# A DLRM tower with a cross network: VectorE's share of a group moved one group later, on top of GpSimd's sum

**Profile.** One profiled execution on the slowest core, in us unless ns is written; L12 is line 12 of the kernel. 1 busy time (PEld: TensorE's weight loads), 2 busy tenths in 40 slices (PEclk: granted clock), 3 DMA queues, 4 the chain that ended last, 5 costly groups with the idle time before them and its releaser, 6 DMA issues.

```text
span 1496.6 us, 27659 instructions
## 1 busy us (share of the span) xinstructions
PE 1332.5 (89%) x6200; PEld 1071.3 (72%) x6200; DVE 1184.9 (79%) x2850; ACT 968.5 (65%) x3345; POOL 1036.6 (69%) x852
## 2 busy tenths in 40 slices
PE   0388998999889988999889998899988998899997
PEld 0266776877778767777768777687777777688776
DVE  2169899599977999679986999869997799958872
ACT  1157776577756777568665777657775677657783
POOL 7688787567866688566885778756886668735651
PEclk9999999999999999999999999999999999999999
DMA  6122211021111221113110221112211122101000
GB/s 209 32 61 50 59 44 42 16 54 44 44 46 41 48 52 33 28 42 66 43 46 6 48 61 44 45 27 44 52 34 45 42 56 52 37 10 41 4 1 0
DMA packets 100444, 65.47 MB, mean 44 GB/s; under 512 B 70853, under 2 KB 77133, under 8 KB 99589
## 3 DMA queue, kind: packets, MB, share of 16 engines
q1 hardware_dynamic: 89513, 60.70, 15.3%
q0 software_dynamic: 10752, 2.77, 2.4%
HBM read 14.04 MB, written 2.24 MB: 11 GB/s over the span
## 4 chain that ended last, share of the span: by engine, by line
PE 64%; DVE 17%; issue 13%; POOL 5%; DVEq 1%; DMA 0%; ACT 0%; POOLq 0%
PE y_act L749 23%; PE y_dve L749 15%; PE cin L728 12%; DVE parts L587 7%; PE g_ps L760 5%; PE misc L770 5%; POOL emb L348 4%; DVE parts L602 2%; DVE parts L609 2%; DVE parts L596 2%; PE misc L781 1%; DVE x L616 1%; DVE res L558 1%; DVE x_lo L566 1%; DVEq L89 1%
## 5 line engine op out<-in xcount | busy, mean ns | idle before, releaser
L431 ACT ACTIVATE scaled<-y_act,x_bd 128x128 f32<-128x128 f32 x2560 | 736.5, 387 | 398.2 <-PE y_act L749 381.3
L587 DVE SCALAR_TENSOR_TENSOR parts<-y_dve,x_bd,parts 128x128 f32<-128x128 f32 x1664 | 473.0, 339 | 146.8 <-PE y_dve L749 146.8
L363 POOL TENSOR_TENSOR parts<-parts,scaled 128x512 f32<-128x512 f32 x384 | 508.2, 1323 | 81.7 <-ACT scaled L431 66.2
L348 POOL DMA_INDIRECT emb<-in_tbl,ids_tile x336 | 360.8, 1074 | 72.3 <-issue 36.2
L749 PE MATMUL y_act<-w_hi,x_hi 128*128 128x512 f32 x768 | 387.2, 504 | 16.1 <-issue 8.1
L363 POOL TENSOR_TENSOR parts<-scaled 128x512 f32<-128x512 f32 x128 | 167.4, 1308 | 277.3 <-ACT scaled L431 261.6
L749 PE MATMUL y_act<-w_hi,x_lo 128*128 128x512 f32 x768 | 304.5, 397 | 0.0
L749 PE MATMUL y_act<-w_lo,x_hi 128*128 128x512 f32 x768 | 303.3, 395 | 0.0
L728 PE MATMUL cin<-z,w 117*128 117x256 f32 (+1 forms) x896 | 268.3, 381 | 0.0
L749 PE MATMUL y_dve<-w_hi,x_hi 128*128 128x512 f32 (+1 forms) x512 | 233.0, 455 | 19.7 <-DVE parts L587 19.7
L749 PE MATMUL y_dve<-w_hi,x_lo 128*128 128x512 f32 (+1 forms) x512 | 195.9, 383 | 0.0
(11 more groups left out here) (73 smaller groups left out, 1080.2 us busy)
## 6 DMA issues: line engine op xcount, KB each, us to landing
x_lay<-x_f SPq DMA_DIRECT2D x558, 78.0 KB
emb<-in_tbl,ids_tile POOLq DMA_INDIRECT x336
x_diag<-x_bd SPq DMA_DIRECT2D x256, 9.8 KB
g_sb<-in_w_t SPq DMA_DIRECT2D x1, 2496.0 KB, 14.1
w<-in_w_t SPq DMA_DIRECT2D x1, 2496.0 KB, 20.0
turned<-emb SPq DMA_DIRECT2D x7, 312.0 KB, 5.3
x_f<-turned SPq DMA_DIRECT2D x7, 312.0 KB
x_f<-turned SPq DMA_DIRECT2D x7, 128.0 KB
```

Of the source, the lines that this page charges most:

```text
L348: nc.gpsimd.indirect_dma_start(out=emb[:, f * D:(f + 1) * D], out_offset=None, in_=tables[f], in_offset=bass.IndirectOffsetOnAxis(ap=ids_t ...
L363: nc.gpsimd.tensor_tensor(out_, a, b, ALU.add).then_inc(s_pool, 1)
L431: ins = nc.scalar.activation(to[:, k * H:(k + 1) * H], y_act[(AC * i + m) % ACT_BANKS][:, k * H:(k + 1) * H], ACT.Copy, scale=x_bd[:, i, j ...
L587: ins = nc.vector.scalar_tensor_tensor(out=acc, in0=y, scalar=x, in1=b1_rows[:, :] if n == 0 else acc, op0=ALU.mult, op1=ALU.add)
```

**Timings so far.**

| what | value |
|---|---|
| time, median of 3 (lowest to highest) | 1496.78 us (1495.8 to 1499.98) |
| time of the profiled execution | 1498.4 us |
| its span | 1496.6 us |
| busy over the span: TensorE / VectorE / ScalarE / GpSimd | 1332.5 / 1184.9 / 968.5 / 1036.6 us |
| busy in 920 to 1100 us, 180 us: TensorE / VectorE / ScalarE / GpSimd | 166.92 / 151.80 / 121.81 / 127.35 us |
| busy in 0 to 100 us (start): TensorE / GpSimd | 35.60 / 72.03 us |
| busy in 1460 to 1497 us (end): TensorE | 27.04 us |
| chain of waits that ended last | TensorE 64%, VectorE 17%, issue 13%, GpSimd 5% |
| granted clock of TensorE, 920 to 1100 us | 1.00 |

**Task.**

```python
def _cin_layer(X0, Xi, W, b):
    H = W.shape[0]
    F0_, Fi = (X0.shape[1], Xi.shape[1])
    Wr = W.reshape(H, F0_, Fi)
    return jnp.einsum('hjk,bjd,bkd->bhd', Wr, X0, Xi) + b[None, :, None]
...
e = jnp.stack([tbl_f[ids[:, f]] for f in range(39)], axis=1)      # (1024, 39, 16)
X1 = _cin_layer(e, e, W0, b0); X2 = _cin_layer(e, X1, W1, b1); X3 = _cin_layer(e, X2, W2, b2)
z = concat([X1.sum(2), X2.sum(2), X3.sum(2)], axis=1)
h = relu(concat([z, dense_ctx], 1) @ W_top1 + b_top1)
h = relu(h @ W_top2 + b_top2)
y = h @ W_top3
```

**Change tried.** VectorE's chunks of group i are computed and consumed in the time of group i+1, after GpSimd's sum of group i is whole: VectorE's multiply-adds take GpSimd's four slabs as their accumulators. The split is 20 j (five chunks) for ScalarE and 19 (five chunks, the last with three) for VectorE, where it was 24 and 15. All of ScalarE's chunks now go through GpSimd (four adds a group, as before), with five slots instead of four. The three merges and the last add of two slabs are replaced by one reduction over four slabs and the bias row, which lies between the two sets of slabs. `g_matmul` stands behind the fifth chunk instead of the third; the layers of the tower behind it move by up to one group.

```diff
--- before.py
+++ after.py
@@ -50,24 +50,23 @@
 SPARE = 64
 FJ = F + 1
 JC = 4
-CHUNKS = -(-F // JC)
-DVE_CHUNKS = [1, 4, 6, 9]
-ACT_CHUNKS = [0, 2, 3, 5, 7, 8]
-DC, AC = len(DVE_CHUNKS), len(ACT_CHUNKS)
+AC, DC = 5, 5
+ORDER = [("act", 0), ("act", 1), ("dve", 0), ("act", 2), ("dve", 1),
+         ("act", 3), ("dve", 2), ("act", 4), ("dve", 3), ("dve", 4)]
 ACT_BANKS = 3
-SLOTS = 4
+ACT_BANK = [0, 1, 2, 0, 1]
+ACT_FREE = [-1, 0, -2, 1, 2]
+SLOTS = 5
 STEPS = F - AC * JC
-RING = AC - 1
-POOL_STEPS = RING - 1
-OWN = 2 + JC
-PARTS = OWN + JC
-MERGES = 3
+POOL_STEPS = AC - 1
+B1 = JC
+PARTS = 2 * JC + 1
 PAIR = 2
 PPT = GPT // PAIR
 ZLEAD = 4
 
 L0_PLACES = [(0, 4), (0, 5), (0, 6), (0, 8), (0, 9), (1, 0), (1, 1)]
-X_BD_PLACES = [11, 5]
+X_BD_PLACES = [11, 6]
 X_F_LOADS = [(0, F), (F, 16), (F + 16, WRAP - F - 16)]
 XF = 16 * len(X_F_LOADS)
 
@@ -89,10 +88,14 @@
     eng.wait_ge(sem, t * per_tile + n)
 
 
-def chunk_j(c):
-
-    start = JC * c - (c > DVE_CHUNKS[-1]) * (CHUNKS * JC - F)
-    return range(start, start + JC - (c == DVE_CHUNKS[-1]) * (CHUNKS * JC - F))
+def act_j(m):
+
+    return range(JC * m, JC * m + JC)
+
+
+def dve_j(m):
+
+    return range(JC * (AC + m), min(JC * (AC + m) + JC, F))
 
 
 def dve_steps(n):
...
@@ -145,10 +147,9 @@
 
         w0_two = scaled[0:KR, :, :].rearrange("p s n -> p (s n)")[:, 0:2 * KT * H].rearrange(
             "p (a k h) -> p a k h", a=2, k=KT)
-        parts = sb("parts", [P, 2, PARTS, H])
-
-        spread = parts[0:WRAP, :, :, :].rearrange("f a p h -> f (a p h)")[:, 0:(NA + NB) * KR].rearrange(
-            "f (n r) -> f n r", n=NA + NB)
+        spread = scaled[0:WRAP, :, :].rearrange("f s n -> f (s n)")[
+            :, 2 * KT * H:2 * KT * H + (NA + NB) * KR].rearrange("f (n r) -> f n r", n=NA + NB)
+        parts = sb("parts", [P, PARTS, H])
         x2 = sb("x2", [P, 2, H])
         x_diag = sb("x_diag", [P, 2, QG, GB, FJ])
 
...
@@ -233,6 +233,11 @@
             bank = first_banks[m][0:KR, :].rearrange("r (k n) -> r k n", k=2)
             copy(x_lay[0:KR, 0, 2 * pair:2 * pair + 2, cols], bank).then_inc(written, 1)
 
+        def slabs(i):
+
+            first = i % 2 * (JC + 1)
+            return parts[:, first:first + JC, :]
+
         def tiles(eng, body):
 
...
@@ -364,15 +369,15 @@
 
             def body(t, first, last):
                 for i in range(GPT):
-                    total = parts[:, i % 2, 2:OWN, :].rearrange("p s h -> p (s h)")
+                    total = slabs(i).rearrange("p s h -> p (s h)")
                     if i == GPT - EARLY // 3 and not last:
                         gather_waits(t + 2)
 
                     wait(pool, s_x2, t, GPT, i - 1)
-                    for m in range(1, RING):
+                    for m in range(1, AC):
 
                         wait(pool, s_scaled, t, GPT * AC, AC * i + m + 1)
-                        slot = (RING * i + m) % SLOTS
+                        slot = (AC * i + m) % SLOTS
                         add(t, POOL_STEPS * i + m - 1, total,
                             scaled[:, (slot - 1) % SLOTS, :] if m == 1 else total, scaled[:, slot, :])
                         if m in GATHER_PLACES and not last:
@@ -400,7 +405,7 @@
 
             def x1_high(t, pair):
 
-                wait(act, s_yact, t, GPT * AC, PAIR * AC * (pair - 1))
+                wait(act, s_ydve, t, GPT * DC, PAIR * DC * (pair - 1))
                 wait(act, s_cin0, t, PPT, pair + 1)
                 c = pair % 2 * PAIR * P
                 nc.scalar.activation(x1_hi[:, c:c + PAIR * P], cin0, ACT.Identity, bias=b0_sb[:, 0:1]).then_inc(s_x1hi, 1)
@@ -415,21 +420,15 @@
                                g_ps[:, 0:GB * FJ].rearrange("k (b j) -> k b j", b=GB)).then_inc(s_gc, 1)
 
             def scale(t, i, m):
-                c = ACT_CHUNKS[m]
                 wait(act, s_yact, t, GPT * AC, AC * i + m + 1)
-                if m < RING:
-
-                    q = RING * i + m - SLOTS
-                    n = POOL_STEPS * (q // RING) + max(q % RING - 1, 0) + 1
-                    wait(act, s_pool, t, GPT * POOL_STEPS, n)
-                    to = scaled[:, (RING * i + m) % SLOTS, :]
-                else:
-
-                    wait(act, s_x2, t, GPT, i - 1)
-                    to = parts[:, i % 2, OWN:PARTS, :].rearrange("p s h -> p (s h)")
-                for k, j in enumerate(chunk_j(c)):
+
+                q = AC * i + m - SLOTS
+                n = POOL_STEPS * (q // AC) + max(q % AC - 1, 0) + 1
+                wait(act, s_pool, t, GPT * POOL_STEPS, n)
+                to = scaled[:, (AC * i + m) % SLOTS, :]
+                for k, j in enumerate(act_j(m)):
                     ins = nc.scalar.activation(to[:, k * H:(k + 1) * H],
-                                               y_act[(AC * i + m) % ACT_BANKS][:, k * H:(k + 1) * H], ACT.Copy,
+                                               y_act[ACT_BANK[m]][:, k * H:(k + 1) * H], ACT.Copy,
                                                scale=x_bd[:, i, j:j + 1])
                 ins.then_inc(s_scaled, 1)
 
@@ -473,20 +472,20 @@
                         scale(t, i, m)
                         if m == 1 and i % PAIR == PAIR - 1 and not (last and i + 1 >= GPT):
                             x1_high(t, (i + 1) // PAIR)
-                        if m == 2:
+                        if m == 2 and i == 2 and not first:
+                            res1_copy(t - 1)
+                            res2_copy(t - 1)
+                        if m == 3:
                             if i > 1:
                                 g_copy(t, i - 2)
                             elif not first:
                                 g_copy(t - 1, GPT - 2 + i)
                     if not first:
-                        if i == 1:
-                            res1_copy(t - 1)
-                            res2_copy(t - 1)
-                        if i == 2:
+                        if i == 3:
                             relu1(t - 1)
-                        if i == 3:
+                        if i == 4:
                             relu2(t - 1)
-                        if i == 4:
+                        if i == 5:
                             y_copy(t - 1)
 
             act.wait_ge(s_w1, 16)
...
@@ -570,68 +570,40 @@
             def multiply_add(t, i, m):
 
                 wait(dve, s_ydve, t, GPT * DC, DC * i + m + 1)
+                if m == 0:
+                    if i % (GPT // 2) == 0:
+                        wait(dve, s_xbd, t, 2, 1 + i // (GPT // 2))
+
+                    wait(dve, s_pool, t, GPT * POOL_STEPS, POOL_STEPS * (i + 1))
                 bank = y_dve[(DC * i + m) % 2]
-                for k, j in enumerate(chunk_j(DVE_CHUNKS[m])):
-                    n = JC * m + k
-                    acc = parts[:, i % 2, n % 2, :]
-                    y = bank[:, k * H:(k + 1) * H]
-                    x = x_bd[:, i, j:j + 1]
-
-                    wait(dve, s_steps, t, GPT * STEPS, STEPS * i + n - 1)
-                    if n == 0:
-
-                        wait(dve, s_x2, t, GPT, i - 1)
-                    if n == 1:
-                        ins = nc.vector.tensor_scalar(acc, y, x, None, ALU.mult)
-                    else:
-                        ins = nc.vector.scalar_tensor_tensor(out=acc, in0=y, scalar=x,
-                                                             in1=b1_rows[:, :] if n == 0 else acc,
-                                                             op0=ALU.mult, op1=ALU.add)
-                    ins.then_inc(s_steps, 1)
-
-            def merge_chunks(t, i):
-
-                wait(dve, s_scaled, t, GPT * AC, AC * (i + 1))
-                wait(dve, s_pool, t, GPT * POOL_STEPS, POOL_STEPS * (i + 1))
-                nc.vector.tensor_tensor(parts[:, i % 2, 2:OWN, :], parts[:, i % 2, 2:OWN, :],
-                                        parts[:, i % 2, OWN:PARTS, :], ALU.add).then_inc(s_merge, 1)
-
-            def merge_halves(t, i):
-
-                wait(dve, s_merge, t, GPT * MERGES, MERGES * i + 1)
-                nc.vector.tensor_tensor(parts[:, i % 2, 2:4, :], parts[:, i % 2, 2:4, :],
-                                        parts[:, i % 2, 4:OWN, :], ALU.add).then_inc(s_merge, 1)
-
-            def merge_steps(t, i):
-
-                wait(dve, s_merge, t, GPT * MERGES, MERGES * i + 2)
+                for k, j in enumerate(dve_j(m)):
+                    acc = slabs(i)[:, k, :]
+                    if m > 0:
+                        wait(dve, s_steps, t, GPT * STEPS, STEPS * i + JC * (m - 1) + k + 1)
+                    nc.vector.scalar_tensor_tensor(out=acc, in0=bank[:, k * H:(k + 1) * H], scalar=x_bd[:, i, j:j + 1],
+                                                   in1=acc, op0=ALU.mult, op1=ALU.add).then_inc(s_steps, 1)
+
+            def x2_sum(t, i):
+
                 wait(dve, s_steps, t, GPT * STEPS, STEPS * (i + 1))
-                nc.vector.tensor_tensor(parts[:, i % 2, 2:4, :], parts[:, i % 2, 2:4, :],
```

(100 more changed lines are left out.)

**Outcome.** The edit saved 3.3% of the run time.

The kernel after takes 1448.39 us (median of 4, 1447.29 to 1452.2) against 1497.95 us for the kernel before on the same chip (median of 4, 1495.8 to 1499.98). The ratio is 0.9674, 95% interval 0.965 to 0.9697: 3.3% faster, 49.6 us. The profiled execution took 1448.32 us, its span is 1446.5 us.

What follows compares the result with a forecast made beforehand. TensorE was taken as the bound in the steady part, 166.92 of 180 us busy, the rest waits for VectorE. Sum: 1497 - 62 (`x2` waits) - 20 (bank waits) - 25 (restarts) + 32 (bank waits) = 1422 us, range 1388 to 1464.

Steps and rivals of the forecast that it cites:

- the restarts: TensorE behind each wait before `g_ps`: some 25 us of slow restarts, hidden in modelled busy time, should go (estimate).
- the waits for `x2`: TensorE before the matmul into `g_ps`: two chunks more of slack should remove 62 us of waiting.
- the waits for VectorE's banks: TensorE before VectorE's chunks: 20 us go, about 32 us remain or come new, 0.5 us in each of 64 pairs.
- The start: Kernel's ends: the end hardly changes, as the first group's missing chunks pay for those behind the last.
- The reduction: VectorE, per group: 640 elements, at most 1.03 us, scaled from 0.412 us for 256; VectorE does about 1.3 us less.
- The rival: VectorE starts late each group for GpSimd's last add; 1 us more in 128 groups, about 1550 us; slower 0.04.

**Why the prediction held, and what in its sum was off.**

The forecast was 1422 us, in a range of 1388 to 1464; 1448.39 us lies in it, and the direction was right. The gain was 49.6 us, the forecast one 75. Of the 25 us that are missing, the restarts with the low clock are some 21, idle time before ScalarE's chunks that the sum did not have is 10, and the waits for `x2` are 2; the waits for VectorE's banks came out 8 us cheaper than forecast and made up for part of it. So the main cost that went was seen rightly, and the time came as near as it did partly because two errors had opposite signs.

**What made the kernel faster** is that the matmul into `g_ps` stands two chunks later, so that TensorE no longer stops for VectorE's `x2`. Moving only this matmul (and ScalarE's copy of its result) in the kernel before gave 1460.46 us against 1500.25, 2.6% of the 3.3%. Putting it back behind the third chunk in the kernel after gave 1487.12 us, with 35.9 us of that wait in 54 places. The new split, the merges taken out and the reduction brought the small rest, 0.9% by the same run.

**The waits for `x2`.** Forecast 62 us off; measured 62.3 to 2.6 us. Right.

**The bank waits** (TensorE waits for a PSUM bank that VectorE still holds). The step said that 20 us would go and 32 us of the same kind come, 0.5 us in each of 64 pairs of groups, 12 us more in all, since VectorE's chunks now stand at places 9 and 10 back to back. Measured 19.7 to 24.0 us, 4 us more; with the loop over tiles written out in both kernels, 15.0 to 28.3, 13 us more. The mechanism holds, at half the size: 43 of the waits, 12.9 us in all and mostly 0.28 us each, stand before the tenth chunk, as in a group in which VectorE also writes the low part of X1. The rest is of other kinds. One wait of 4.61 us stands at the start of the kernel, for VectorE's very first multiply-adds. Where one tile passes into the next without a turn of the loop, and in the last tile, a wait of 1.0 to 1.1 us stands behind the 1.8 us addition that prepares the tower's input on VectorE.

**The restarts.** This term failed: "some 25 us of slow restarts behind each wait" were to go, a figure for which the prediction had no row. TensorE's busy time fell by only 3.6 us (1332.5 to 1328.9). With the loop written out in both kernels, so that the half clock behind the turns is out of the picture, it fell by 11.9 us (1331.3 to 1319.4). What some fifty waits hide is thus near 12 us together, half of what was put down. The kernel after with the matmul put back behind the third chunk agrees: 12.4 us more busy time with 54 waits.

**What was not in the sum.** The kernel's code for one tile is looped over by a branch back, five times. TensorE stood 1.9 to 2.3 us at each turn before, 10.8 us in all, and 3.3 to 4.0 us after, 17.9 us. In the kernel after the granted clock fell behind all five turns (0.50 to 0.66 in the first 2 us), in the kernel before behind two of the five (0.50 and 0.61, the others 1.00). Writing the loop out gave 23.4 us in the kernel after and 12.9 in the one before, and most of the difference is busy time: 9.5 us against 1.2. That VectorE's lateness had covered this cost before is not shown: the kernel before got back 10.1 of the 10.8 us that TensorE stood at its turns. The Trainium skill, "Runtime: NRT & Kernel Launch", section "Instruction fetch mechanics", says that a taken branch to code outside the fetched window forces a fetch before the engine can go on. The rows agree as far as they go: TensorE waits there for nothing but "issue" in the kernel after, the stop is gone without the branch, and the instruction queue moves 108 packets with the loop and 77 without, as the profile shows for the kernel after and for its written-out form:

```profile
q14 instruction: 108, 0.88, 0.2%
```

```profile
q14 instruction: 77, 0.63, 0.2%
```

The written-out form also executes 22642 instructions in place of 26645, so the packets alone do not show a second fetch. Why a single turn became longer (3.3 to 4.0 us from 1.9 to 2.3) is open. Both parts of the change lengthen it alone: in the kernel before with only the matmul into `g_ps` moved the five stops were 2.8 to 3.3 us, 15.2 in all, and in the kernel after with that matmul put back they were 3.3 to 3.8 us, 17.6 in all. In the latter the waits for `x2` were back, 35.9 us of them, and the turns stayed long. Nothing tells apart a later fetch, a fetch slowed by the layout transfers (DMA at 101 GB/s in the stretch of one stop after, at 92 GB/s in that of one before) and the state of the other engines.

**The start.** The step said that the start and end hardly change. The end did not: the last `x2` stands 25.6 us before the end of the span after and 25.4 before. At the start VectorE's first multiply-add now needs GpSimd's sum, and GpSimd is still gathering for tile 1. VectorE stands 20.57 us, until 101.43 us. TensorE waits 6.66 and 4.61 us there, where the kernel before had waits of 2.99, 0.34, 0.62 and 0.86 us, and the granted clock was 0.63 and 0.69 from 90 to 110 us, where it had been 1.00. But the first `x2` begins only 2.8 us later (109.4 us, from 106.6). A small miss.

**The reduction.** It was put at 1.03 us at most, scaled by elements from one that reads PSUM; it takes 1.30 us. With it VectorE's busy time fell by 0.74 us a group (94.8 us in all), where the step had about 1.3. Little should hang on that, as VectorE has 257.1 us of idle time before its multiply-adds; no run changed it by itself.

**The rival** (VectorE's first multiply-add late in each group for GpSimd's last add) did not come about: apart from the first group, VectorE's waits before its multiply-adds are for TensorE, 235.6 of 257.1 us.

Put together by spans: -59.7 (waits for `x2`) + 4.3 (banks) - 3.6 (busy time, half clock in it) + 9.6 (16.1 to 25.7 us idle before ScalarE's chunks: 7.1 from the turns, the rest from the start) = -49.4 us, of 50.1.

**What to carry to other kernels.**

When an in-order engine stops for a value that comes late by 1 to 2 us, first move the instruction that needs it behind work that is ready: two constants, the place of the matmul and that of the copy behind it, gave four fifths of what the whole restructuring gave. Moving the consumer back is cheap as long as buffers and later consumers allow it (here a later consumer whose place was not moved waited 9.6 us), and a shorter producer list without it gave little. Do not take the stops at the turn of a hardware loop as fixed when the order of work around them changes: they, and the low clock behind them, are priced best by writing the loop out once in both kernels.

**What the runs showed of the hardware.**

- A turn of a hardware loop over a body of a whole tile stopped TensorE for 1.9 to 4.0 us; without the branch the same passage shows only the 1.05 us wait for VectorE in the kernel after, and in the kernel before no wait of that size outside the one before `g_ps`.
- Behind a stop of 3.54 us TensorE ran at a granted clock of 0.50 and matmuls of 512 columns started 0.43 us apart, then 0.23 us at 1.00. The Trainium skill, "TensorE: Matmul & The Clock Gate", Part 1, says that idling brings the array down to 1.2 GHz; the trace agrees. The length of the stop did not decide it alone: in the kernel before a stop of 2.34 us was followed by a granted clock of 1.00 and one of 2.33 us by 0.50; in the kernel before with the matmul moved, one of 3.31 us was followed by 1.00 and one of 2.80 us by 0.50.
- VectorE's merge of two SBUF slabs (512 elements) had no fixed price, the reduction has. Duration of one, minimum / median / maximum in ns, by line, of the kernel before and of the kernel after:

```profile
L596 DVE TENSOR_TENSOR parts<-parts x128: 672/1273/2376, 101.6 to 1469.6; 128x512 f32<-128x512 f32 x128
```

```profile
L591 DVE TENSOR_REDUCE x<-parts x128: 1232/1299/1330, 109.4 to 1420.9; 128x128 f32<-128x640 f32 x128
```

  The Trainium skill, "SBUF — State Buffer", section "SBUF: two separate sides", says that a VectorE operation with two SBUF inputs and a GpSimd operation that reads SBUF exclude each other. The spread of the merge, which has two SBUF inputs, and the steadiness of the reduction, which has one, fit that. No run isolated it, and one such input is no warrant of a fixed time: the addition that prepares the tower's input has one too, and its eight instances took 853 to 1844 ns in the kernel after.
- A reduction of 5 strided elements to one, 128 times, took 1.30 us for 640 elements, 2.0 ns each; the one from PSUM that reduces 256 elements by 16 took 0.41 us, 1.6 ns each.
